# Eight-core graph layer with residual layer norm: first loads and TensorE warm-up reordered, last tile's residual seeded from rows

## The diff under test

The first `xT` chunk is loaded and rounded in two column halves, like the first LANG weight chunk, and `z_first` starts on the halves that are there; it and the slot of weight chunk 0 get semaphores of their own. The warm-up is 3 matmuls on a constant zero, which wait for nothing, and 15 on `ripple`, columns alternating 4/3 and -5/3. `z_job` with j = 0 waits for its input chunk by chunk. The last tile's residual is loaded as rows (with the others of its group), split into hi and lo in the space of `zT[LANG]`, and multiplied by an identity as the weight: two matmuls of 256 columns a half instead of four of 128. In the tail, `bn_aggr` and `normalise` of the earlier tiles are issued sooner; the additions of epsilon for the last two tiles, and tile 6's minus mean and shift, move between VectorE, GpSimd and ScalarE.

```diff
--- before.py
+++ after.py
@@ -70,8 +70,9 @@
         zT = [sb(f"zT{i}", [P, DC, 2, ROWS], F32R) for i in range(2)]
         c_hi, c_lo = w_hi[LANG], w_lo[LANG]
         v_hi, v_lo = w_hi[GRAV], w_lo[GRAV]
-
-        zeros = sb("zeros", [P, 2 * P], F32R)
+        last_rows_hi, last_rows_lo = zT[LANG][:, 0, 0, :], zT[LANG][:, 0, 1, :]
+
+        ripple = sb("ripple", [P, P, 2], F32R)
         ident = sb("ident", [P, P])
         ident_r = sb("ident_r", [P, P], F32R)
         ident_own = sb("ident_own", [P, N])
@@ -85,6 +86,7 @@
         minus_half = sb("minus_half", [P, TILES])
         plus_half = sb("plus_half", [P, TILES])
         ln_eps = sb("ln_eps", [P, 1])
+        eps_mass = sb("eps_mass", [P, 1])
         table_probe = sb("table_probe", [P, 1])
 
         cross = sb("cross", [P, TILES, 2, N], F32R)
@@ -121,8 +123,10 @@
         shift = sb("shift", [P, GROUPS * TILES])
 
         stage_loaded = [[sem(f"stage_loaded{i}_{c}") for c in range(DC)] for i in range(4)]
-        first_loaded = [sem(f"first_loaded{h}") for h in range(2)]
-        first_hi_ready = sem("first_hi_ready")
+        first_w_loaded = [sem(f"first_w_loaded{h}") for h in range(2)]
+        first_h_loaded = [sem(f"first_h_loaded{h}") for h in range(2)]
+        first_w_hi_ready = sem("first_w_hi_ready")
+        first_h_hi_ready = sem("first_h_hi_ready")
         rows_loaded = [sem(f"rows_loaded{g}") for g in range(GROUPS)]
         small_loaded = sem("small_loaded")
         out_stored = sem("out_stored")
@@ -130,7 +134,9 @@
         w_lo_ready = [sem(f"w_lo_ready{i}") for i in range(4)]
         h_hi_ready = [sem(f"h_hi_ready{g}") for g in range(GROUPS)]
         h_lo_ready = [sem(f"h_lo_ready{g}") for g in range(GROUPS)]
-        zeros_ready = sem("zeros_ready")
+        ripple_ready = sem("ripple_ready")
+        last_rows_hi_ready = sem("last_rows_hi_ready")
+        last_rows_lo_ready = sem("last_rows_lo_ready")
         consts = sem("consts")
         table_ready = sem("table_ready")
         own_ready = sem("own_ready")
@@ -217,10 +223,11 @@
             def load(slot, c, src):
                 sp.dma_start(stage[slot][:, c, :], src).then_inc(stage_loaded[slot][c], 16)
 
-            for c in range(DC):
+            for half, cols_ in enumerate(HALVES):
+                sp.dma_start(stage[XT_SLOT[0]][:, 0, cols_], xT[0, 0][:, cols_]).then_inc(first_h_loaded[half], 16)
+            for c in range(1, DC):
                 load(XT_SLOT[0], c, xT[0, c])
-                if c > 0:
-                    load(W_SLOT[LANG], c, wT_lang[c])
+                load(W_SLOT[LANG], c, wT_lang[c])
             for c in range(DC):
                 load(W_SLOT[GRAV], c, wT_grav[c])
             for c in range(DC):
@@ -239,8 +246,7 @@
             sp.dma_start(scal[:, 1:2], log_sigma.partition_broadcast(P)).then_inc(small_loaded, 16)
             sp.wait_ge(h_lo_ready[1], DC)
 
-            sp.dma_start(rows[1][:, 0:LAST[1], :],
-                         x_rows[1, 0:LAST[1]].rearrange("t p d -> p t d")).then_inc(rows_loaded[1], 16)
+            sp.dma_start(rows[1][:, :, :], x_rows[1].rearrange("t p d -> p t d")).then_inc(rows_loaded[1], 16)
             for g in range(GROUPS):
                 for t in range(TILES):
                     if (g, t) == LAST:
@@ -259,15 +265,16 @@
             pool.memset(minus_half[:, :], -0.5).then_inc(consts, 1)
             pool.memset(plus_half[:, :], 0.5).then_inc(consts, 1)
             pool.memset(ln_eps[:, :], EPS_LN).then_inc(consts, 1)
+            pool.memset(eps_mass[:, :], EPS_LN * D).then_inc(consts, 1)
             pool.memset(least_sum[:, :, :], EPS_DEG).then_inc(consts, 1)
             pool.memset(kT_hi[:, :, :].bitcast(F32), 0.0).then_inc(consts, 1)
             pool.memset(kT_lo[:, :, :].bitcast(F32), 0.0).then_inc(consts, 1)
-            pool.wait_ge(consts, 8)
+            pool.wait_ge(consts, 9)
             pool.affine_select(out=ident[:, :], in_=ident[:, :], compare_op=ALU.not_equal, fill=1.0,
                                base=0, pattern=[[-1, P]], channel_multiplier=1).then_inc(consts, 1)
             pool.wait_ge(own_ready, 4)
             pool.tensor_scalar(not_eye[:, :], ident_own[:, :], -1.0, 1.0, ALU.mult, ALU.add).then_inc(consts, 1)
-            pool.wait_ge(consts, 10)
+            pool.wait_ge(consts, 11)
             pool.wait_ge(small_loaded, 64)
             pool.tensor_tensor(mask[:, :], adj_own[:, :], not_eye[:, :], ALU.mult).then_inc(mask_ready, 1)
             pool.wait_ge(scalars, 8)
@@ -304,18 +311,14 @@
                 pool.tensor_tensor(shift[:, i:i + 1], minus_mean[:, i:i + 1], rstd[:, i:i + 1],
                                    ALU.mult).then_inc(shift_ready, 1)
 
-            for i in range(LATE):
+            for i in range(LATE + 1):
                 pool.wait_ge(moments_ready, i + 1)
                 pool.tensor_tensor(var_eps[:, i:i + 1], moments[:, i, 1:2], ln_eps[:, :], ALU.add).then_inc(var_ready, 1)
                 pool.wait_ge(var_ready, i + 1)
                 inverse_root(i, var_eps[:, i:i + 1])
-                minus_means(i)
-                shifts(i)
-            pool.wait_ge(moments_ready, LATE + 1)
-            minus_means(LATE)
-            pool.wait_ge(var_ready, LATE + 1)
-            inverse_root(LATE, var_eps[:, LATE:LATE + 1])
-            shifts(LATE)
+                if i < LATE:
+                    minus_means(i)
+                    shifts(i)
             pool.wait_ge(moments_ready, LATE + 2)
             inverse_root(LATE + 1, moments[:, LATE + 1, 1:2])
 
@@ -335,47 +338,67 @@
                         last = pe.matmul(psum, a, b, start=(n == 1), stop=(n == 3 * len(pairs)))
                 return last
 
-            def warm_up(n):
-                pe.wait_ge(zeros_ready, 1)
-                for _ in range(n):
-                    pe.matmul(gram[:, 0, :, :], zeros[:, 0:P], zeros[:, :], start=True, stop=True)
+            def warm_up(zero, rippled):
+                zero_weights = nc.const_aps.tensor(0.0, (P, P), F32).bitcast(F32R)
+                zero_rows = nc.const_aps.tensor(0.0, (P, 2 * P), F32).bitcast(F32R)
+                for _ in range(zero):
+                    pe.matmul(gram[:, 0, :, :], zero_weights, zero_rows, start=True, stop=True)
+                pe.wait_ge(ripple_ready, 2)
+                rows_ = ripple[:, :, :].rearrange("p n s -> p (n s)")
+                for _ in range(rippled):
+                    pe.matmul(gram[:, 0, :, :], rows_[:, 0:P], rows_, start=True, stop=True)
 
             def z_first():
 
                 w, g = LANG, 0
                 operands = ((w_hi, hT_hi), (w_hi, hT_lo), (w_lo, hT_hi))
+
+                def product(c, n, j, cols_=slice(0, D), start=False):
+                    a, b = operands[n]
+                    pe.matmul(bank(("z", g, w, j))[:, cols_], a[w][:, c, j * P:(j + 1) * P], b[g][:, c, cols_],
+                              start=start, stop=False, skip_group_check=j < DC // 2)
+
+                pe.wait_ge(first_w_hi_ready, 1)
+                pe.wait_ge(first_h_hi_ready, 1)
+                for j in range(DC // 2):
+                    product(0, 0, j, HALVES[0], start=True)
+                pe.wait_ge(h_hi_ready[g], 1)
+                for j in range(DC // 2):
+                    product(0, 0, j, HALVES[1])
+                pe.wait_ge(w_hi_ready[w], 1)
+                for j in range(DC // 2, DC):
+                    product(0, 0, j, start=True)
                 for c in range(DC - 1):
-                    for n, (a, b) in enumerate(operands):
+                    for n in range(len(operands)):
                         if (c, n) == (0, 0):
-                            pe.wait_ge(first_hi_ready, 1)
-                        else:
-                            pe.wait_ge((w_hi_ready[w], h_lo_ready[g], w_lo_ready[w])[n], c + 1)
+                            continue
+                        pe.wait_ge((w_hi_ready[w], h_lo_ready[g], w_lo_ready[w])[n], c + 1)
                         if n == 0:
                             pe.wait_ge(h_hi_ready[g], c + 1)
                         for j in range(DC):
-                            if (c, n, j) == (0, 0, DC // 2):
-                                pe.wait_ge(w_hi_ready[w], 1)
-                            pe.matmul(bank(("z", g, w, j)), a[w][:, c, j * P:(j + 1) * P], b[g][:, c, :],
-                                      start=(c == 0 and n == 0), stop=False)
+                            product(c, n, j)
                 c = DC - 1
                 pe.wait_ge(w_lo_ready[w], DC)
                 pe.wait_ge(h_lo_ready[g], DC)
                 for j in range(DC):
                     for n, (a, b) in enumerate(operands):
                         last = pe.matmul(bank(("z", g, w, j)), a[w][:, c, j * P:(j + 1) * P], b[g][:, c, :],
-                                         start=False, stop=(n == 2))
+                                         start=False, stop=(n == 2), skip_group_check=j < DC // 2)
                     last.then_inc(ring_filled, 1)
 
```

(136 more changed lines are left out.)

## The program it belongs to

```python
z_l, z_g, v = h @ W_lang.T, h @ W_grav.T, h @ W_V.T
zn  = z_l / max(norm(z_l), EPS)
A_l = max(zn @ zn.T, 0) * not_eye
d2  = max(sq + sq.T - 2 * z_g @ z_g.T, 0)        # sq: squared norms of z_g
A_g = exp(-d2 / (2 * sigma**2)) * not_eye
K_l, K_g = A_l * adj / rowsum, A_g * adj / rowsum
K   = w * K_l + (1 - w) * K_g                    # w = sigmoid(gate_logit)
x   = layernorm(x + (K @ v) @ W_O.T)             # no scale, no bias
```

## Baseline

| what | before |
|---|---|
| median of 3 runs (lowest to highest) | 111.57 us (111.33 to 111.92) |
| profiled execution, its own time | 111.19 us |
| span of its slowest core (core 7) | 109.7 us |
| spans of cores 0 to 7 | 108.9, 107.1, 109.4, 106.1, 109.2, 109.6, 107.3, 109.7 us |
| mean granted TensorE clock, cores 0 to 7 | 0.982, 0.997, 0.987, 0.993, 0.998, 0.967, 0.996, 0.985 |
| busy on core 7: PE, DVE, ACT, POOL | 100.8 (92%), 69.3 (63%), 45.1 (41%), 17.4 (16%) us |
| chain that ended last, by engine | PE 86%, DMA 6%, DVE 2% |

### Profiler output for the unedited kernel

How to read it: one execution, slowest core, us unless ns; L and a number is a source line. 1 busy time by engine, 2 the same in 40 slices (tenths; PEclk the granted TensorE clock), 3 DMA queues, 4 the chain that set the end, 5 groups by cost and what they waited for, 6 DMA issues and landing times.

```text
span 109.7 us, 1710 instructions; the slowest of 8 cores (106.1 to 109.7 us)
## 1 busy us (share of the span) xinstructions
PE 100.8 (92%) x483; PEld 85.0 (78%) x483; DVE 69.3 (63%) x150; ACT 45.1 (41%) x87; POOL 17.4 (16%) x55
## 2 busy tenths in 40 slices
PE   4948999999999999999999999999999999999910
PEld 4816788889888888889888898888888888888900
DVE  0019994497497643897627933594736888576870
ACT  2223281668766532222272322722226034529660
POOL 6000020000020000028000000009000004337550
PEclk9999999999999999999999999999999999999995
DMA  0899999997470000000000000000000000021655
GB/s 11 151 313 314 239 314 276 334 352 244 143 274 25 0 0 0 6 0 0 0 0 0 0 0 0 6 0 3 0 0 0 0 0 0 6 99 56 231 191 191
DMA packets 6280, 10.36 MB, mean 94 GB/s; under 512 B 1024, under 2 KB 1536, under 8 KB 6272
## 3 DMA queue, kind: packets, MB, share of 16 engines
q1 hardware_dynamic: 5840, 9.87, 29.5%
q10 hardware_dynamic: 432, 0.39, 1.2%
HBM read 8.16 MB, written 2.10 MB: 94 GB/s over the span
## 4 chain that ended last, share of the span: by engine, by line
PE 86%; DMA 6%; DVE 2%; issue 1%; POOLq 1%; ACTq 0%; ACT 0%; DVEq 0%
PE ring L335 35%; PE ring L400 20%; PE ring L358 10%; PE gram L443 7%; DMA stage<-wT_lang 6%; PE ring L431 4%; PE cross_T L335 3%; PE aux L335 2%; PE ring L365 2%; PE aux L464 1%; PE aux L473 1%; PE cross_T L454 1%; POOLq L43 1%; DVE stage L845 0%; DVE stats L806 0%
## 5 line engine op out<-in xcount | busy, mean ns | idle before, releaser
L335 PE MATMUL ring<-hT_hi,w_hi 128*128 128x512 f32 x40 | 15.6, 391 | 0.0
L335 PE MATMUL ring<-hT_lo,w_hi 128*128 128x512 f32 x40 | 15.6, 389 | 0.0
L335 PE MATMUL ring<-hT_hi,w_lo 128*128 128x512 f32 x40 | 15.6, 389 | 0.0
L540 ACT ACTIVATE zT<-ring 128x512 fp32r<-128x512 f32 x14 | 8.4, 598 | 16.8 <-PE ring L335 13.3
L540 ACT ACTIVATE w_hi<-ring 128x512 fp32r<-128x512 f32 (+1 forms) x13 | 7.3, 564 | 19.1 <-PE ring L400 11.9
L683 DVE TENSOR_TENSOR w_lo<-ring,w_hi 128x512 fp32r<-128x512 f32 (+1 forms) x13 | 8.4, 650 | 10.5 <-ACT w_hi L540 10.4
L683 DVE TENSOR_TENSOR zT<-ring,zT 128x512 fp32r<-128x512 f32 x14 | 9.5, 689 | 8.3 <-ACT zT L540 8.2
L400 PE MATMUL ring<-w_hi,hT_hi 128*128 128x512 f32 (+1 forms) x36 | 13.2, 368 | 0.0
L400 PE MATMUL ring<-w_hi,hT_lo 128*128 128x512 f32 (+1 forms) x36 | 13.2, 367 | 0.0
L400 PE MATMUL ring<-w_lo,hT_hi 128*128 128x512 f32 (+1 forms) x36 | 13.2, 365 | 0.0
L687 DVE TENSOR_TENSOR w_lo<-stage,w_hi 128x512 fp32r<-128x512 f32 x16 | 10.5, 694 | 0.9 <-ACT w_hi L532 0.9
(11 more groups left out here) (129 smaller groups left out, 180.2 us busy)
## 6 DMA issues: line engine op xcount, KB each, us to landing
stage<-xT SPq DMA_DIRECT2D x8, 256.0 KB, 8.9
out<-stage SPq DMA_DIRECT2D x7, 256.0 KB, 2.1
stage<-wT_grav SPq DMA_DIRECT2D x4, 256.0 KB, 8.8
stage<-w_v SPq DMA_DIRECT2D x4, 256.0 KB, 6.8
stage<-wT_o SPq DMA_DIRECT2D x4, 256.0 KB, 7.2
stage<-x SPq DMA_DIRECT2D x1, 1024.0 KB, 10.5
stage<-wT_lang SPq DMA_DIRECT2D x3, 256.0 KB, 7.3
stage<-x SPq DMA_DIRECT2D x1, 768.0 KB, 6.7
```

What stands on the lines that cost most here:

```text
L335: last = pe.matmul(psum, a, b, start=(n == 1), stop=(n == 3 * len(pairs)))
L540: act.activation(dst, bank(name), ACT.Copy).then_inc(hi_written, 1)
```

## Forecast, written ahead of the run

TensorE, carrying 86% of the chain of waits, was taken to bound the kernel. From 111.57 us, 2.5 for the start and 0.3 for the tail were subtracted, giving 108.8 us, range 107.2 to 111.0.

## Timing with the edit

Change in run time: -3.5%.

The kernel after the change takes 107.46 us against 111.34 us before, medians of 6 runs each; the ratio is 0.9649, 95% interval 0.9603 to 0.9696. One of the six runs took 120.03 us, with two cores at a mean granted clock of 0.83; the comparison leaves it out, and the experiments come back to that clock.

The account below looks back on a forecast made before the run.

Parts of the forecast that it names:

- the whole spread of the cores: Start of the kernel: `z_first` ends 3.56 us earlier on the fastest core than the slowest, whose span is 3.6 us longer.
- The start: First matmuls on half of the first chunk: slowest core ends `z_first` near 19.4 us instead of 21.87, 2.5 us saved.
- The expected wait for GRAV: After an early start: a core through early waits for the GRAV chunks, only softened by waits by chunk; no separate size.
- the longer, toggling warm-up: Before the first real matmuls: slowest core expected to reach full rate earlier, counted within the 2.5 us.
- The tail: After the last matmul: two small VectorE steps, 0.15 and 0.14 us, leave the last chain; 0.3 us counted.
- the residual's shorter matmuls: Residual of the last tile: they fill a wait for `v` and bring nothing more.
- The other side: Idle after warm-up stays, one core at half rate, `z_first` at 21.9 us, tail delays a `v` bank: 112.2 us; slower 0.08.
- the starting value: Time of the kernel before from which the forecast subtracts its gains: 111.57 us.

## Review

### Why the prediction was right, and where its sizes were off

**What bounds the kernel.** The prediction said that TensorE carries the chain without pause, so that a gain at its first job reaches the end undiminished. Right on the slowest cores: from the end of `z_first` to the start of the last matmul it is 82.44 us before and 82.41 us after. That the start explains the whole spread of the cores was not right for one of them. Before, core 5 had its data early and still had a span of 109.6 us: it waited 2.33 us for the last GRAV chunk ahead of the second job, and its granted clock was then 0.50 from 21 to 23 us. From the end of `z_first` to the end of the span it took 89.8 us, the other seven 87.7 to 88.0 us.

**The start: the gain mis-sized.** The prediction took 2.5 us from the slowest core, ending `z_first` at 19.4 us, because it expected the loads to arrive late on some core still and the early cores to wait for the GRAV chunks. Measured were 3.56 us: 21.87 us before, 18.31 us after. It took the late arrival as given, and this was what the change mostly removed. Before, in each pair of cores one rounded its first `xT` chunk at about 4 us and the other at 5.3 to 6.1 us; with the chunk in two column halves all eight start to round the first half by 4.88 us. It is not so in every execution: in one of seven profiles of kernels with the halves one core had its first half only at 5.48 us. The expected wait for GRAV did not come, no core shows one after the change, and with the old wait put back it was 0.35 us at most.

**The main cause.** The column halves of the first `xT` chunk carry the gain: the first products start earlier on the late cores, and TensorE no longer runs them at half rate. With the chunk whole again and all the rest of the change kept, the kernel took 110.97 us, ratio to before 0.9978 (0.9936 to 1.0020), against 107.46 us and 0.9649 with the halves. With the chunk whole, TensorE idled 1.45 to 2.26 us after the warm-up on the four late cores and ran most of the first chunk's products at half rate. With 32 warm-up matmuls instead of 15 to bridge that stretch, a core with equally late data (second products at 8.79 against 8.75 us) ended `z_first` at 19.46 instead of 21.87 us. By this, of the 3.56 us, 2.41 are the half rate and 1.15 the late data themselves. The split rests on one core of one profile, as six of the eight cores of that run fell to a granted clock of 0.81.

Before the change the sixteen warm-up matmuls are 0.22 us apart on every core, and on core 3 sixteen matmuls of the same shape from 21.03 us on are 0.12 us apart: the warm-up ended before TensorE had its full rate. The Trainium skill, "TensorE: Matmul & The Clock Gate", Part 1, says that the array is held at half its clock by default and released by activity; the slow warm-up agrees with that. On the slowest core, 1.50 us of idling followed, and another 0.71 us after two products, and 512 columns took 0.43 us, the 1.2 GHz level, until about 14 us. The profile's clock record says 1.00 for this core there, so it is the spacing of the matmuls that shows it. On core 0 of the same run the record has it: two products ran at full rate after 1.33 us of idling and two more after another 1.33 us, and the granted clock was 0.50 from 9.5 to 12.5 us.

An idle stretch does not always cost the rate. On core 3 before the change TensorE idled 1.59 us between the first products and the next, and on core 6 after it 1.79 us while waiting for the second LANG chunk, and both went on at full rate. With the chunk whole and the rest of the change kept, two cores with early data idled 1.14 and 1.19 us at the same place, and only one of them fell to half rate. What decides between the two outcomes was not tested.

That it is one core of each pair (0 and 1, 2 and 3, 4 and 5, 6 and 7) that gets its chunk late is told by all four profiles with the chunk whole. The Trainium skill, "HBM Reference", Specifications (TRN2), says that the two cores of a domain share its bandwidth; the pairing agrees with that, but what puts one core's 256 KB ahead of the other's was not tested.

**The warm-up: the wrong reason, and a condition missed.** The prediction expected the longer, toggling warm-up to bring the full rate sooner. Put alone into the kernel before, it gave 111.17 us, ratio 1.0001 (0.9965 to 1.0036): it helps the cores with early data, which ended `z_first` at 17.3 to 18.2 instead of 18.3 to 19.8 us, and hardly the late ones, the last of which ended at 21.52 instead of 21.87 us. With zeros for the pattern, `z_first` ended nearly as early as with it, between 17.4 and 19.2 us on the cores of undiminished clock in two profiles (with the pattern 17.1 to 18.3 us, also in two). The pattern is needed for something that the prediction did not consider. With zeros, at least one pair of cores had a mean granted clock of 0.83 in each of 11 runs on two chips; in the two profiled ones it fell to 0.81 between 13 and 14.2 us and stayed there to the end. The kernel then takes 119.3 to 119.9 us, slower than before (on the second chip 1.0797, interval 1.0701 to 1.0894, beside 0.9676 for the kernel after). The old 16 matmuls on zeros with the new loads gave the same, 120.08 us, in five of five runs. So halves and pattern are worth their 3.5% only together, and even together 2 of 10 runs had a pair of cores near 0.83 and took 120.03 and 122.14 us.

**The tail: no gain.** The prediction counted 0.3 us for two VectorE steps taken off the last chain. From the last matmul's start to the end of VectorE's last step it is 2.53 us before and 2.62 us after. The addition of epsilon had run in a gap of the dependence from statistics to aggregation: 0.60 us from the start of one to the start of the other with it, 0.61 without. The other step, the late variance, ended at 104.40 us, and the second statistics started at 104.70 us, 0.11 us after the end of the last matmul, as they do after the change (0.10 us), so they had to wait for the matmul in any case. The term should have been nothing. That the residual's shorter matmuls bring nothing more was nearly right: they take 0.48 instead of 0.84 us, but the last product is now preceded by 0.27 us of standing still: the rest part of `v` is written by 100.57 us, and the product starts at 100.72.

**The other side.** The prediction's case for a slower kernel was an idle stretch that stays on one core. It is what the chunk kept whole shows, on four cores and not on one, and it leads to no change, not to 112.2 us. The real danger was another, the granted clock of 0.81.

**The sum.** 111.57 - 2.5 - 0.3 = 108.8 us was forecast, 107.46 measured, a gap of 1.3 us. Of this 0.23 us is the starting value, as the kernel before took 111.34 us in six runs and not the 111.57 us of three. The gain itself was 3.88 us instead of 2.8, and the missing 1.1 us is the start, 3.56 for 2.5. In the tail 0.3 us was counted and 0.09 us was lost; that the total comes out so near the start's miss alone is luck, since the last stores were 0.30 us shorter in the profiled runs, and nothing shows that this is the change's doing.

**What stays open.** The waits by chunk for the first GRAV job: with the old wait the kernel took 107.24 to 108.73 us in three runs, ratio 0.9757 (0.9660 to 0.9855), which overlaps that of the whole change. Why the pattern keeps the clock up was not found. With the chunk whole, 16 matmuls on zeros brought the low clock in 6 of 33 runs only, with the halves in all; that both cores of a pair starting together brings it on is a guess from this, not shown. Ones in place of the pattern gave both outcomes, two runs near 108 and three near 119.5 us.

### What to carry to other kernels

Where several cores load the same kind of data at once, read the arrival of the first chunk on every core and not only on the slowest: a spread of 2 us there can cost more than itself if TensorE idles behind a warm-up that has not yet brought the full rate, here 2.41 us of rate on top of 1.15 us of delay. Make the first transfer small enough that it lands on all cores while the warm-up still runs, or soon after. And before a step is counted as taken from the last chain, look whether it stands in a gap that its neighbours leave anyway.

### What the hardware showed that was not expected

The granted clock has a third value here, 0.81, which a pair of cores takes at a stroke and keeps: in the stretches from 14 to 100 us core 0 of the kernel with a warm-up on zeros shows 0.81 throughout while core 2 of the same run shows 1.00. Its span is 117.6 us against 105.4. With the first chunk in halves, the data of 15 warm-up matmuls, over by about 5.3 us, change how often it comes: 0 of 11 runs were free of it with zeros, 8 of 10 with columns of 4/3 and -5/3. With the chunk whole, 27 of 33 runs were free of it with 16 matmuls on zeros. With the chunk whole and 32 patterned matmuls it came on between 8 and 9 us in the profiled run and on at least four cores in all six runs, on a chip on which 3 of 7 runs of the kernel before had it as well.

The Trainium skill, "TensorE: Matmul & The Clock Gate", Part 1, tells of a peak-current limiter that takes a whole die to 13/16 of its clock once three of its cores run dense matmuls. The level agrees with the 0.81 of the trace. The rest differs: in these runs it took pairs of cores, in several runs one pair of a die while the other kept its clock, and in two profiled runs of the kernel after all eight cores ran matmuls from 20 to 100 us with at most 0.2 us of pause and at 1.00. The measurement decides, so a kernel like this can be planned at full clock but has to be measured for how often it gets it.
